# First attention: order of ScalarE's late copies and of GpSimd's masking of k

## The diff under test

GpSimd masks k directly behind the first subtraction, ahead of the second, and computes the inverse standard deviation behind the second subtraction, where before it stood between the first and the second. ScalarE does the two late copies of transposes one after the other, ahead of the second exponential, where before the second exponential stood between them. No operation is added or removed.

```diff
@@ GpSimd, first attention
                 if live(it, B):
                     shift(0)
-                if live(fur, B):
-                    inv_std(fur, 1 - par, a)
-                if live(it, B):
-                    shift(1)
                 if live(nxt, B):

                     pool.wait_ge(a["kt"], nxt + 1)
@@
                     pool.tensor_tensor(k0[:, npar], kt0[:].unsqueeze(1).to_broadcast([H * HD0, HB, S]),
                                        own_head[:].unsqueeze(2).to_broadcast([H * HD0, HB, S]), ALU.mult
                                        ).then_inc(a["k"], 1)
+                if live(it, B):
+                    shift(1)
+                if live(fur, B):
+                    inv_std(fur, 1 - par, a)
                 if live(it, B):
                     shift(2)
                     shift(3)
@@ ScalarE, first attention
                     exponent(0)
                 if live(prv, B):
                     copy_probs(2)
+                    copy_probs(3)
                 if live(it, B):
                     exponent(1)
-                if live(prv, B):
-                    copy_probs(3)
-                if live(it, B):
                     exponent(2)
                 if live(far, B):
```

## The computation

```python
def _L0_xattn_ref(query, key, value, mask, attn_bias, Wq, bq, Wk, bk, Wv, bv, Wo, bo):
    q = (query @ Wq + bq).reshape(B, L, H, D).transpose(0, 2, 1, 3)
    k = (key @ Wk + bk).reshape(B, S, H, D).transpose(0, 2, 1, 3)
    v = (value @ Wv + bv).reshape(B, S, H, D).transpose(0, 2, 1, 3)
    scores = jnp.einsum('bhld,bhsd->bhls', q, k) * SCALE + attn_bias
    scores = jnp.where(mask == 0, -jnp.inf, scores)
    probs = jax.nn.softmax(scores, axis=-1)
    out = jnp.einsum('bhls,bhsd->bhld', probs, v)
    out = out.transpose(0, 2, 1, 3).reshape(B, L, DIM)
    return out @ Wo + bo

x = x + jnp.tanh(g_xattn[0]) * _L0_xattn_ref(_layernorm(x, axis=-1), ctx_1024, ctx_1024,
                                             mask, bias, ...)
```

## Baseline

| | before |
|---|---|
| median of three runs | 1037.84 us |
| the profiled execution | 1036.23 us |
| its span in the profile | 1034.5 us |
| TensorE (matmul) busy | 851.7 us, 82% |
| VectorE busy | 719.7 us, 70% |
| ScalarE busy | 523.0 us, 51% |
| GpSimd busy | 437.5 us, 42% |

### One profiled run, no edit

How to read it: one execution, slowest core, us unless ns; L and a number is a source line. 1 busy time by engine, 2 the same in 40 slices (tenths; PEclk the granted TensorE clock), 3 DMA queues, 4 the chain that set the end, 5 groups by cost and what they waited for, 6 DMA issues and landing times. The chain is left out here.

```text
span 1034.5 us, 27527 instructions
## 1 busy us (share of the span) xinstructions
PE 851.7 (82%) x8550; PEld 677.9 (66%) x8551; DVE 719.7 (70%) x1700; ACT 523.0 (51%) x1088; POOL 437.5 (42%) x560
## 2 busy tenths in 40 slices
PE   0648888888887799699999999999999971079995
PEld 0425555555555477489999999999998871046663
DVE  3648999999997577488878778888887743034442
ACT  1325666666665455276666666666666520023331
POOL 2436666666677222333333333333333413724443
PEclk9869999999999799799999999999999965579998
DMA  5675555555554200000000000000000011222221
GB/s 167 199 164 127 136 136 136 136 136 136 136 139 146 66 0 0 6 11 6 7 7 5 5 5 7 5 5 5 5 2 1 16 68 46 102 65 70 68 67 28
DMA packets 111130, 66.44 MB, mean 64 GB/s; under 512 B 77401, under 2 KB 106844, under 8 KB 110960
## 3 DMA queue, kind: packets, MB, share of 16 engines
q1 hardware_dynamic: 107584, 59.55, 22.6%
q0 software_dynamic: 2784, 6.33, 1.7%
q10 hardware_dynamic: 720, 0.00, 0.0%
HBM read 54.38 MB, written 11.93 MB: 64 GB/s over the span
## 5 line engine op out<-in xcount | busy, mean ns | idle before, releaser
L515 POOL TENSOR_TENSOR b_t<-b_t,rden 128x480 f32<-128x480 f32 x128 | 125.1, 987 | 271.4 <-DVE rden L1194 271.4
L487 POOL TENSOR_TENSOR b_t<-b_t,mx 128x480 f32<-128x480 f32 x128 | 126.1, 986 | 89.5 <-DVE mx L1225 89.1
L964 ACT ACTIVATE b_t<-b_t 128x480 f32<-128x480 f32 x128 | 77.6, 606 | 81.0 <-POOL b_t L487 80.8
L1029 ACT COPY prT<-bank 120x512 f32<-120x512 f32 x128 | 69.0, 590 | 93.9 <-PE bank L762 93.9
L1349 DVE TENSOR_TENSOR b_t<-bank,mx 128x480 f32<-128x480 f32 x128 | 84.2, 658 | 12.8
L1222 DVE TENSOR_TENSOR b_t<-bank,w_t 128x480 f32<-128x480 f32 x128 | 83.5, 653 | 13.6 <-PE bank L618 13.3
L958 ACT COPY prT<-bank 120x512 f32<-120x512 f32 x128 | 71.2, 582 | 32.1 <-PE bank L629 32.0
L1225 DVE TENSOR_REDUCE mx<-b_t 128x4 f32<-128x480 f32 x128 | 83.6, 653 | 4.4
L1346 DVE TENSOR_REDUCE mx<-bank 128x4 f32<-128x480 f32 x128 | 83.1, 649 | 2.7 <-PE bank L743 2.7
L1189 DVE TENSOR_REDUCE den<-b_t 128x4 f32<-128x480 f32 x128 | 82.3, 643 | 2.6 <-ACT b_t L1035 0.5
L1477 DVE TENSOR_TENSOR work<-bank,b_t 128x512 f32<-128x512 f32 x39 | 27.0, 692 | 81.7 <-PE bank L902 81.7
(11 more groups left out here) (211 smaller groups left out, 2044.8 us busy)
## 6 DMA issues: line engine op xcount, KB each, us to landing
w_t<-in_fside_Bx16xSxS SPq DMA_DIRECT2D x128, 240.0 KB, 2.8
sorted_rows<-blank SPq DMA_DIRECT2D x1, 5031.0 KB, 21.9
ctx_tok<-in_ctx SPq DMA_DIRECT2D x64, 60.0 KB, 1.9
work<-sorted_rows SPq DMA_DIRECT2D x39, 65.0 KB, 1.8
work<-sorted_rows SPq DMA_DIRECT2D x39, 64.0 KB, 1.9
rec<-in_x SPq DMA_DIRECT2D x32, 64.0 KB, 2.3
w_t<-in_L_ffn_W SPq DMA_DIRECT2D x1, 2048.0 KB, 8.9
b_t<-in_L_ffn_b SPq DMA_DIRECT2D x1, 2048.0 KB, 7.0
```

The costliest lines, as they stand in the source:

```text
L487: pool.tensor_tensor(s, s, mx[:, par, HB * j:HB * j + HB].unsqueeze(2).to_broadcast([L, HB, S]), ALU.subtract).then_inc(a["shifted"], 1)
L515: pool.tensor_tensor(p, p, rden[:, par, HB * j:HB * j + HB].unsqueeze(2).to_broadcast([L, HB, S]), ALU.mult).then_inc(s["normed"], 1)
L964: act.activation(p, p, ACT.Exp).then_inc(a["exp"], 1)
```

## Timing with the edit

The kernel now needs 1.7% more time.

The kernel after the change takes 1054.67 us (median of four runs, 1054.43 to 1057.22) against 1038.2 us before: the ratio estimated over all the runs is 1.0167, 95% interval 1.0145 to 1.019 (the two medians alone give 1.0159). It is slower by 16.5 us, where the prediction had 24 us. The profiled execution after took 1054.75 us, with a span of 1053.0 us, 18.5 us over the span before. All of it arises in the first attention: the first normalisation of the feed-forward block starts at 341.4 us before and at 360.1 us after, 18.7 us later.

A forecast was written before the change was run, and what follows sets the result against it. VectorE was taken to bound the first attention; 0.95 us in each of 29 sequences, at most 27.5 us, partly absorbed early, gave 22 to 28 us more, with nothing from ScalarE: 1062 us, range 1046 to 1067.

The forecast's parts named there:

- VectorE sets the pace of the first attention: In a steady stretch of the first attention VectorE is busy 56.02 of 60 us, ScalarE 37.52, GpSimd 41.50.
- The rstd comes late, and VectorE stands about 0.7 us: First attention: rstd ready at about 208.6 us, VectorE reaches the normalisation at 207.92, so it stands some 0.7 us.
- The normalisation waits out the GpSimd operation in flight: VectorE's normalisation would end with GpSimd's third subtraction (209.59 instead of 208.64), starting the fourth bias addition 0.95 us later.
- ScalarE's earlier copies buy nothing, since the copies are off the path: ScalarE's part does the same copies one place earlier and should by itself gain nothing.
- Some six early steps absorb part of the cost: Early stretch, VectorE busy only 48.66 of 60 us: some six sequences may absorb part, leaving 22 to 28 us.
- The next scores need that normalisation's transposes, sooner or later, and so move with it: The next sequence's scores move with the 0.95 us delay, paid in 29 sequences: at most 27.5 us.
- the cost of GpSimd's half: Late rstd and held normalisation in the first attention: at most 29 x 0.95 us, 22 to 28 us in all.
- The strongest way to the other side: Normalisation precedes third subtraction, costing about 0.3 us; ScalarE's earlier copies give that back: 1039 us. Faster 0.03, within 0.3% 0.05.

## Looking back

### Why the prediction was right in its direction and wrong in some of its steps

The main cause of the slowdown is the place of GpSimd's two rstd operations. With the whole change but those two operations put back directly behind the first subtraction, the kernel took 1026.33 us (ratio 0.9908 to the kernel before); with them behind the second subtraction, as in the change, 1054.67 us (ratio 1.0167). The difference is 26.8 us by the ratios, about 0.9 us in each of the 29 sequences that still have a later one to normalise.

- **VectorE sets the pace of the first attention.** This held. A delay of VectorE's chain came out nearly whole: with nothing but the two rstd operations moved, a step (one sequence) went from 8.41 to 9.36 us, by 0.94 us before rounding, and the forecast was 0.95.
- **The rstd comes late, and VectorE stands about 0.7 us.** The mechanism was right, the wait was 0.49 us (10.3 us in 21 steps). Most of the missing 0.2 us is VectorE coming later, which was not foreseen: its conversion of the mask now falls into GpSimd's mask of k and takes 405 ns instead of 224.
- **The normalisation waits out the GpSimd operation in flight.** This was a guess from one coincidence of two end times, and it was right. With GpSimd's third subtraction held until the normalisation is done, each normalisation took 345 to 348 ns instead of 926, and the kernel 1037.07 us (ratio 1.0014), 15.8 us less. That is what the whole hold was worth in the kernel after the change, and not its share of the 26.8 us, because the normalisation was held before the move too: 754 ns with the rstd back in its place. Of the 0.94 us that the move adds to a step, the wait for the rstd is 0.49, the longer normalisation 0.17 (926 against 754 ns) and the longer conversion 0.18 (405 against 229 ns); the last 0.1 us is not assigned. The Trainium skill, page "SBUF — State Buffer", section "Who interferes with whom", says that VectorE in a mode that uses two ports and GpSimd take a shared port pair for a whole instruction, and whichever issues second is fully blocked; the normalisations here agree, 926 ns behind a subtraction of GpSimd and 347 ns without one.
- **ScalarE's earlier copies buy nothing, since the copies are off the path.** This is the step that failed. With ScalarE's half alone the kernel took 1026.03 us, ratio 0.9908, 9.5 us less. The prediction took the busy share (37.5 of 60 us for ScalarE) for a proof that its order does not matter. But the fourth copy stood behind an exponential that waits for GpSimd, and behind that copy stood TensorE's transposes of x, its last product with v and the next scores; the wait list of the kernel before showed 25.0 us of TensorE waiting there (120 to 320 us). In steady steps the earlier copy was worth only 0.13 us each, in the first ones far more: 5.9 us from the arrival of a late row of x near 62 us to the sixth reciprocal of the first attention (46.8 us instead of 52.7).
- **Some six early steps absorb part of the cost.** This was true of the kernel before, and not of the change as a whole. In the same stretch, from the row of x to the sixth reciprocal, GpSimd's half alone took 54.9 us against 52.7 before, 2.2 us more, where six sequences at 0.94 us would make 5.6. But with ScalarE's half in both kernels the late rstd added 5.9 us there (53.8 against 48.0), so nothing was absorbed. The idle time that the prediction counted on was in good part VectorE's wait for scores (4.6 us from 62 to 110 us), and ScalarE's half took that wait to 0.8 us.
- **The next scores need that normalisation's transposes, sooner or later, and so move with it.** The scores moved for another reason. The normalisation of a step is transposed in the next step: after the change the transposes run at 208.22 us and that step's normalisation starts at 209.24. What held the scores back was the fourth mask product, which waits for the fourth bias addition (27.3 us of waits of TensorE's weight loads in 21 steps).

The measured 1054.67 us lay inside the range of 1046 to 1067. The likeliest time of 1062 was 7 us too high: the cost of GpSimd's half was forecast at 22 to 28 us and measured at 26.8 (29.3 when it was run without ScalarE's half), but ScalarE's gain of 9.5 us was missing from the sum. The strongest way to the other side had put both together, but let GpSimd's part cost only about 0.3 us a step; the measured 0.9 kept it far from 1039 us.

### What to carry to other kernels

Before moving an operation back on a helping engine, find who reads its result and when: two operations of 0.7 us together cost 26.8 us here in 29 sequences, because the pacing engine needed them 0.5 us before they came. When an engine's order changes, look at what stands behind the moved operation on the other engines, and not at its busy share: a wait list that names a copy is a term to put into the sum. Its size is not the price, which is what the pacing engine loses by it: TensorE's 25.0 us behind ScalarE's copies were worth about 2.8 us in the steady steps, and the larger gain lay in the early ones, where VectorE itself waited for scores. Split a change of two parts into its halves; here one was worth -0.9% and the other cost 2.6 to 2.8%, and the sum hid both.

### What the runs showed of the hardware

The time for which VectorE is held up by GpSimd is booked as busy time of VectorE's instruction, not as a wait: the normalisations count as 926 ns each after the change and as 347 ns when nothing of GpSimd is in flight, and no wait list names the difference. The normalisation was released by the rstd, GpSimd's third subtraction follows the rstd in its own program, and in a step after the change the subtraction began first, by 0.13 us (209.11 against 209.24). The normalisation then ended 0.08 us behind the subtraction (209.24 + 0.93 against 209.11 + 0.98).

The hold also takes the small conversion of the mask from int32 to bf16: 224 ns where it begins with none of GpSimd's large operations in flight, 405 ns where it falls into the mask of k, and up to 923 ns where it begins just behind the start of that mask (327.65 against 327.50 us); in both cases it ends 0.07 to 0.08 us behind that operation of GpSimd. The Trainium skill, page "VectorE: DVE Perf Modes", section "What auto-detection actually checks", ties the mode with two ports to a single source and a destination both in SBUF with outermost non-unit dimensions both even or equal; this conversion, 120 columns from SBUF to SBUF, agrees with it, as it is held, though the profile does not name the mode. So a wait added on GpSimd, which was busy 37.64 of 60 us from 180 to 240 us, and which keeps its third subtraction back until VectorE has normalised, made the kernel after the change 15.8 us faster.

TensorE's granted clock fell in one step and not in the one before it, though its stands differ by less than half a microsecond. With GpSimd's half alone it stood 0.91 and 1.34 us in one step, and its mean granted clock from 211.4 to 214.7 us was 0.51 of full speed, the lower of its two levels (1.2 GHz), after 1.00 just before; in the step before that one it stood 0.45 and 1.33 us at the same two places, and the clock stayed at 1.00 from 202 to 205 us.
